# Single-head, single-tile steps in a new order with a table of PSUM banks, and row flags made on GpSimd

### What is the reference?

```
scores = einsum(q, k) * 384**-0.5 + adj + adj            # 12 heads of width 32
row_nonzero = any(scores != 0, axis=-1, keepdims=True)
scores = where(row_nonzero, scores, -inf)
p = nan_to_num(softmax(scores))
x = layernorm(x + (p @ v) @ Wo.T + bo)                   # part A
h = x
for l in range(2):                                       # part B
    m_left, m_right = h @ W_left[l].T, h @ W_right[l].T
    u = upper triangle and diagonal of h @ m_left.T, lower triangle of h @ m_right.T   (/ sqrt(384))
    e = exp(u) * adj
    ctx = e / (sum(e) + 1e-10) @ (h @ W_lin[l].T + b_lin[l])
    h = relu((ctx - mean) / (std + 1e-3) * ln_a[l] + ln_b[l])
out = layernorm(x + h)                                   # part C
```

### What does the change do?

All steps of part A's heads become steps of one head, and the steps XT, V, O, ht, lin, u, e and ctx steps of one tile or bank; every engine gets a new order. PSUM banks are taken from a table, and TensorE waits, for each use of a bank, for the last reader of the unit before it in that bank. `prob` and `pt` are indexed by head modulo 4. GpSimd makes the flag of a nonzero row, and the scaling multiplies by the reciprocal and by the flag.

```diff
         ORDERS = {
             "pe": [
-                ("XT",), ("QK", 0), ("QK", 1), ("ht", 0), ("m", 0, 0), ("QK", 2), ("S", 0), ("m", 0, 1),
-                ("m", 0, 2), ("S", 1), ("V",), ("u", 0), ("S", 2), ("lin", 0), ("T", 0), ("ctx", 0), ("S", 3),
-                ("T", 1), ("ht", 1), ("PV", 0), ("T", 2), ("S", 4), ("m", 1, 0), ("S", 5),
-                ("lin", 1), ("T", 3), ("m", 1, 1), ("m", 1, 2), ("PV", 1), ("T", 4), ("u", 1),
-                ("T", 5), ("PV", 2), ("O",), ("ctx", 1), ("AT",),
+                ("XT", 0), ("XT", 1), ("ht", 0, 0), ("QK", 0), ("ht", 0, 1), ("QK", 1), ("m", 0, 0),
+                ("m", 0, 1), ("lin", 0, 0), ("S", 0), ("S", 1), ("m", 0, 2), ("S", 2), ("S", 3), ("QK", 2),
+                ("u", 0, 0), ("u", 0, 1), ("T", 0), ("lin", 0, 1), ("S", 4), ("S", 5), ("T", 1), ("T", 2),
+                ("S", 6), ("ctx", 0, 0), ("ctx", 0, 1), ("S", 7), ("V", 0), ("V", 1), ("S", 8), ("T", 3),
+                ("S", 9), ("ht", 1, 0), ("ht", 1, 1), ("PV", 0), ("S", 10), ("T", 4), ("m", 1, 0), ("T", 5),
+                ("m", 1, 1), ("T", 6), ("m", 1, 2), ("T", 7), ("lin", 1, 0), ("S", 11), ("u", 1, 0),
+                ("lin", 1, 1), ("PV", 1), ("T", 8), ("T", 9), ("T", 10), ("T", 11), ("u", 1, 1), ("PV", 2),
+                ("O", 0), ("O", 1), ("ctx", 1, 0), ("ctx", 1, 1), ("AT",),
             ],
             "act": [
-                ("XT",), ("QK", 0), ("zc",), ("ht", 0), ("QK", 1), ("m", 0, 0), ("m", 0, 1), ("QK", 2),
-                ("m", 0, 2), ("S", 0), ("S", 1), ("u", 0), ("e", 0), ("lin", 0), ("T", 0), ("S", 2),
-                ("z", 0), ("T", 1), ("ht", 1), ("S", 3), ("PV", 0), ("T", 2), ("m", 1, 0), ("lin", 1), ("S", 4),
...
+                ("XT", 0), ("XT", 1), ("ht", 0, 0), ("zc",), ("QK", 0), ("ht", 0, 1), ("m", 0, 0), ("QK", 1),
+                ("lin", 0, 0), ("m", 0, 1), ("S", 0), ("m", 0, 2), ("S", 1), ("S", 2), ("QK", 2), ("S", 3),
+                ("u", 0, 0), ("u", 0, 1), ("T", 0), ("e", 0, 0), ("lin", 0, 1), ("e", 0, 1), ("S", 4), ("T", 1),
+                ("T", 2), ("S", 5), ("S", 6), ("z", 0), ("T", 3), ("ht", 1, 0), ("ht", 1, 1), ("S", 7),
...
             "pool": [
-                ("affine",), ("residual",), ("keep",), ("e", 0), ("ctx", 0), ("bo",), ("e", 1), ("O",),
-                ("ctx", 1), ("AT",),
+                ("affine",), ("residual",), ("any", 0), ("any", 1), ("keep",), ("e", 0, 0), ("e", 0, 1),
+                ("any", 2), ("ctx", 0), ("any", 3), ("any", 4), ("any", 5), ("bo",), ("e", 1, 0), ("e", 1, 1),
+                ("O",), ("ctx", 1), ("AT",),
             ],
         }
...
+        BANKS = {
+            0: [("S", 3), ("T", 1), ("S", 8), ("T", 5), ("T", 7), ("T", 8), ("PV", 2), ("O", 1)],
...
+            6: [("ht", 0, 1), ("m", 0, 1), ("u", 0, 0), ("ctx", 0, 1), ("m", 1, 0), ("lin", 1, 0), ("u", 1, 1),
+                ("ctx", 1, 0)],
...
+        def bank_free(pe, unit, ta, tb, first_a, first_b):
+
+            row = [s for s in ORDERS["pe"] if s in BANK and BANK[s] == BANK[unit]]
+            k = row.index(unit)
+            older = [(s, ta if s[0] in A_STEPS else tb) for s in reversed(row[:k])]
+            before_a = (tb if ta is None else None if first_a else ta - 1)
+            before_b = None if tb is None or first_b else tb - 1
+            older += [(s, before_a if s[0] in A_STEPS else before_b) for s in reversed(row)]
+            for s, t in older:
+                if t is not None:
+                    done, per, k = READ[s]
+                    pe.wait_ge(done, at(t, per, k))
+                    return
...
                     if name == "N":
                         g, = arg
                         hs = slice(2 * g, 2 * g + 2)
                         dve.wait_ge(s_exp, at(ta, 2 * HEADS, 4 * g + 4))
                         dve.reciprocal(rsum[:, hs, :], esum[:, hs, :]).then_inc(s_rec, 1)
                         dve.wait_ge(s_rec, at(ta, PAIRS, g + 1))
-
-                        dve.scalar_tensor_tensor(out=rsum[:, hs, :], in0=asum[:, hs, :], scalar=0.0,
-                                                 in1=rsum[:, hs, :], op0=ALU.not_equal,
-                                                 op1=ALU.mult).then_inc(s_rn, 1)
-                        dve.wait_ge(s_rn, at(ta, PAIRS, g + 1))
-                        for i in range(2):
+                        dve.wait_ge(s_any, at(ta, PAIRS, g + 1))
+                        for h in (2 * g, 2 * g + 1):
                             for n in range(NT):
-                                p = prob[:, g % 2, i, n, :]
-                                ins = dve.tensor_scalar(p, p, rsum[:, 2 * g + i, n:n + 1], None, ALU.mult)
+                                p = prob[:, h % PER, n, :]
+                                ins = dve.tensor_scalar(p, p, rsum[:, h, n:n + 1], any_[:, h, n:n + 1],
+                                                        ALU.mult, ALU.mult)
                             ins.then_inc(s_norm, 1)
...
+                    if name == "any":
+                        g, = arg
+                        hs = slice(2 * g, 2 * g + 2)
+                        if not first_a:
+                            pool.wait_ge(s_norm, at(ta - 1, HEADS, 2 * g + 2))
+                        wait_apart(pool, s_abs, at(ta, 2 * HEADS, 4 * g + 4))
+                        pool.tensor_scalar(any_[:, hs, :], asum[:, hs, :], 0.0, None,
+                                           ALU.is_gt).then_inc(s_any, 1)
```

More of the change, by code:

```diff
@@ L268, in adj_resnorm_kernel @@
[L268 to L274, removed]
@@ new lines, in adj_resnorm_kernel @@
+                ("any", 2), ("ctx", 0), ("any", 3), ("any", 4), ("any", 5), ("bo",), ("e", 1, 0), ("e", 1, 1),
+                ("O",), ("ctx", 1), ("AT",),
+            ],
+        }
+        READ = {}
+        for u in range(2):
+            READ["XT", u] = (xt_lo, 2, u + 1)
+        for m in range(HC):
+            READ["QK", m] = (qk_lo, HC, m + 1)
+            READ["PV", m] = (ot_lo, HC, m + 1)
+        for n in range(NT):
+            READ["V", n] = (v_out, NT, n + 1)
+            READ["O", n] = (o_sum, NT, n + 1)
@@ new lines, in adj_resnorm_kernel @@
+        for h in range(HEADS):
+            READ["S", h] = (s_neg, 2 * HEADS, 2 * h + 2)
+            READ["T", h] = (pt_out, HEADS, h + 1)
+        READ["AT",] = (at_done, 1, 1)
+        for l in range(LAYERS):
+            for u in range(2):
+                READ["ht", l, u] = (h_lo_s, 4, 2 * l + u + 1)
+                READ["lin", l, u] = (l_lo_s, 4, 2 * l + u + 1)
+                READ["u", l, u] = (u_mask, 4, 2 * l + u + 1)
+                READ["ctx", l, u] = (z_ready, 4, 2 * l + u + 1)
+            for u in range(HC):
+                READ["m", l, u] = (m_lo_s, 6, 3 * l + u + 1)
@@ new lines, in adj_resnorm_kernel @@
+        BANKS = {
[6 rows of a table added]
+                ("ctx", 1, 1)],
+            6: [("ht", 0, 1), ("m", 0, 1), ("u", 0, 0), ("ctx", 0, 1), ("m", 1, 0), ("lin", 1, 0), ("u", 1, 1),
+                ("ctx", 1, 0)],
+            7: [("ht", 0, 0), ("lin", 0, 0), ("lin", 0, 1), ("ht", 1, 0), ("m", 1, 2), ("lin", 1, 1)],
+        }
+        BANK = {unit: k for k, units in BANKS.items() for unit in units}
+        LATE_AFTER = {"pool": {}, "sp": {"QK": 2, "xres": 6}}
+        for eng in ("pe", "act", "dve"):
+            LATE_AFTER[eng] = {"QK": 2, "S": 1}
@@ new lines, in of @@
+        def of(unit):
+            return bank[BANK[unit]]
+        def bank_free(pe, unit, ta, tb, first_a, first_b):
[10 more added lines that the diff above has]
+                    return
@@ L459, in body @@
                         turn_slice(arg[0])
+                    unit = (name, *arg)
+                    if unit in BANK:
+                        bank_free(pe, unit, ta, tb, first_a, first_b)
+                        o = of(unit)
                     if name == "XT":
+                        u, = arg
                         pe.wait_ge(x_in, at(ta, 16, 16))
[L462 to L469, removed]
+                        for c in ((0, 1), (2,))[u]:
+                            for n in range(NT):
+                                mm = pe.transpose(o[:, (c % 2) * N + n * P:(c % 2) * N + (n + 1) * P],
+                                                  xin[:, n, c * P:(c + 1) * P], ident[:, :])
+                        mm.then_inc(xt_full, 1)
                     if name == "QK":
                         m, = arg
[L472 to L481, removed]
+                        first_hi = ((xt_hi, at(ta, 2, 1)), None, (xt_hi, at(ta, 2, 2)))
+                        first_lo = ((xt_lo, at(ta, 2, 1)), None, (xt_lo, at(ta, 2, 2)))
                         for half, w in enumerate((Q_, K_)):
@@ L509, in body @@
-                    if name == "T":
-                        g, = arg
-                        for i in range(2):
[L512 to L517, removed]
-                            for kt in range(NT):
-                                for n in range(NT):
```

(180 more changed lines are left out.)

345 lines of the change are left out of this document (99 added, 246 removed), and 25 rows, old and new, of tables (BANKS, ORDERS).

### Where does the old version spend its time?

How to read it: one execution, slowest core, us unless ns; L and a number is a source line. 1 busy time by engine, 2 the same in 40 slices (tenths; PEclk the granted TensorE clock), 3 DMA queues, 4 the chain that set the end, 5 groups by cost and what they waited for, 6 DMA issues and landing times.

```text
span 2238.2 us, 48650 instructions
## 1 busy us (share of the span) xinstructions
PE 1964.5 (88%) x14134; PEld 1809.7 (81%) x14134; DVE 1513.6 (68%) x5026; ACT 1447.4 (65%) x4703; POOL 442.2 (20%) x620
## 2 busy tenths in 40 slices
PE   4789989888989889899889898988898989998985
PEld 4588888878888888888878888888888888888875
DVE  4477776667776677776667677667777667777663
ACT  4477666677666677666667766667766667766652
POOL 0011221211221211221221222121122121122121
PEclk8699999999999999999999999999999999999997
DMA  6112222112222112222112222111222211222100
GB/s 166 54 41 60 68 68 54 48 46 55 68 68 53 47 50 54 68 68 63 44 47 50 68 68 68 43 50 43 68 68 68 50 47 39 68 68 68 44 25 9
DMA packets 132836, 128.80 MB, mean 58 GB/s; under 512 B 21954, under 2 KB 132804, under 8 KB 132804
## 3 DMA queue, kind: packets, MB, share of 16 engines
q1 hardware_dynamic: 132804, 128.42, 23.5%
HBM read 40.25 MB, written 12.58 MB: 24 GB/s over the span
## 4 chain that ended last, share of the span: by engine, by line
PE 49%; ACT 20%; issue 16%; DVE 9%; POOL 4%; SPq 1%; ACTq 1%; DMA 0%; DVEq 0%; POOLq 0%
PE bank L430 8%; PE bank L425 7%; ACT junk L688 7%; PE bank L426 7%; ACT prob L693 6%; PE bank L415 5%; PE bank L520 5%; PE bank L417 4%; PE bank L416 4%; PE bank L534 4%; ACT pt L703 3%; PE bank L505 2%; POOL ex L1050 2%; PE bank L573 1%; ACT cz L780 1%
## 5 line engine op out<-in xcount | busy, mean ns | idle before, releaser
L693 ACT ACTIVATE prob<-prob,nmax 128x256 f32<-128x256 f32 x768 | 380.3, 498 | 0.0
L688 ACT ACTIVATE junk<-prob 128x256 bf16<-128x256 f32 x768 | 309.6, 406 | 5.3 <-DVE nmax L866 3.6
L1050 POOL TENSOR_TENSOR ex<-ex,adjT 128x256 f32<-128x256 f32 x128 | 92.9, 747 | 1106.3 <-ACT ex L764 1106.3
L425 PE MATMUL bank<-h_hi,w_hi 128*128 128x256 f32 x1152 | 297.1, 287 | 16.4 <-ACT h_hi L727 15.0
L866 DVE CUSTOM_DVE_ANT_0 prob<-bank,adj_in 128x256 f32<-128x256 f32 x768 | 279.3, 420 | 39.2 <-PE bank L505 24.9
L426 PE MATMUL bank<-h_hi,w_lo 128*128 128x256 f32 x1152 | 290.3, 281 | 0.0
L749 ACT ACTIVATE m_hi<-bank 128x512 fp32r<-128x512 f32 x192 | 110.3, 592 | 231.2 <-PE bank L430 231.2
L883 DVE TENSOR_SCALAR prob<-prob,rsum 128x256 f32<-128x256 f32 x768 | 251.3, 390 | 6.8
L520 PE MATMUL bank<-ident,prob 128*128 128x128 f32 x1536 | 222.7, 291 | 36.2 <-DVE prob L883 36.2
L520 PEld LDWEIGHTS bank<-ident,prob 128*128 128x128 f32 x1536 | 187.6, 150 | 80.8 <-DVE prob L883 54.1
L920 DVE TENSOR_TENSOR m_lo<-bank,m_hi 128x512 fp32r<-128x512 f32 x192 | 132.0, 688 | 171.3 <-ACT m_hi L749 171.3
(11 more groups left out here) (128 smaller groups left out, 5040.3 us busy)
## 6 DMA issues: line engine op xcount, KB each, us to landing
stack<-qk_part SPq DMA_DIRECT2D x1152, 64.0 KB, 2.0
xin<-in_x_dram SPq DMA_DIRECT2D x32, 384.0 KB, 3.8
x<-in_x_dram SPq DMA_DIRECT2D x32, 384.0 KB, 3.5
out_dram<-cz SPq DMA_DIRECT2D x32, 384.0 KB, 2.5
adj_in<-in_adj_dram SPq DMA_DIRECT2D x32, 256.0 KB, 2.7
prob<-in_L_gnn_Wq_dram SPq DMA_DIRECT2D x3, 192.0 KB, 2.5
prob<-in_L_gnn_Wk_dram SPq DMA_DIRECT2D x3, 192.0 KB, 3.0
prob<-in_L_gnn_Wv_dram SPq DMA_DIRECT2D x3, 192.0 KB, 6.7
```

What stands on the lines that cost most here:

```text
L425: pe.matmul(o, lh, rh, start=k == 0, stop=False)
L688: act.activation(junk[:, n, :], prob[:, g % 2, h % 2, n, :], ACT.Abs, accum_out=asum[:, h, n:n + 1]).then_inc(s_abs, 1)
L693: act.activation(p, p, ACT.Exp, bias=nmax[:, h, n:n + 1], scale=-1.0, accum_out=esum[:, h, n:n + 1]).then_inc(s_exp, 1)
L1050: pool.tensor_tensor(ex[:, J, :], ex[:, J, :], adjT[:, J, :], ALU.mult).then_inc(u_adj, 1)
```

### How long did it take before?

| | before |
|---|---|
| median of 3 runs | 2248.4 us (2242.51 to 2249.2) |
| profiled execution, its own time | 2239.89 us |
| its span | 2238.2 us |
| TensorE matmul busy (PE) | 1964.5 us, 88% |
| TensorE weight load busy (PEld) | 1809.7 us, 81% |
| VectorE busy (DVE) | 1513.6 us, 68% |
| ScalarE busy (ACT) | 1447.4 us, 65% |
| GpSimd busy (POOL) | 442.2 us, 20% |
| mean granted TensorE clock | 0.965 |

### What did the forecast say?

The prediction took TensorE, with matmuls busy 88% of the span, to bound the kernel. It summed 2248 - 75 - 38 + 32 = 2167 us, with 2110 to 2235 us 8 times in 10.

### What happened to the run time?

New time over old: 0.9045, so faster.

| | before | after |
|---|---|---|
| median | 2245.45 us (2239.16 to 2249.2, 4 runs) | 2031.11 us (2028.28 to 2031.62, 4 runs) |
| ratio | | 0.9045 (95% interval 0.902 to 0.9071) |
| profiled execution, its span | 2238.2 us | 2029.3 us |
| mean granted TensorE clock | 0.965 | 0.982 |
| mean turn of the loop | 66.80 us | 60.25 us |

The mean turn is read between two transposes of xin 28 turns apart: (2097.26 - 226.97) / 28 before and (1904.79 - 217.80) / 28 after. The difference, 6.55 us, times 31 turns is 203 us, nearly the whole gain of 214 us.

A forecast was written before the change was run, and what follows sets the result against it.

The forecast's parts named there:

- can only win back the holes: TensorE: the change leaves the matmuls as they are, so gains come only from holes between them, three recurring ones totalling 166.5 us.
- The wait for the first layer's normalised rows: TensorE's transpose of the first layer's result waits for ScalarE's rows, 2.7 us a turn; 75 of 89.7 us should go.
- Waits for copied and for scaled probabilities: TensorE's products and transposes wait 40.6 + 36.2 = 76.8 us; single-head transposes between larger products should remove about half, 38 us.
- New waits: TensorE: x1's transposes wait for the layernorm, ht (0, 1) for a bank; estimated loss 1 us a turn, 32 us.
- The wait of ht (0, 1) for the bank that ctx (1, 0) holds: TensorE: ht (0, 1) needs that bank until ScalarE has read it; part of the estimated 32 us of new waits.
- The flags: Moving the row flag takes 49.1 us off VectorE's busy time; counted as no gain because VectorE has slack.
- The strongest way to a slower time: ScalarE's exponentials before bank-freeing copies delay TensorE 2 us a turn: 2269 us; slower by over 0.3% had chance 0.13.

### Why was the prediction wrong in its size?

The forecast was 2167 us with 2110 to 2235 us; the kernel took 2031.11 us, ratio 0.9045. TensorE bounds the kernel, as forecast, and most of the gain is holes closed between its unchanged matmuls. The forecast named 81 us of gain where 214 us came. Point by point:

- **The main cause of the outcome** is the new order together with its table of banks. With both put back, in otherwise the new code, the kernel took 0.9784 of the time before; with only the fixed banks of before for the attention's steps put back (and the scores of one head moved by one step, to fit them), 0.9626. Of the gain of 9.5 points, 7.4 need order and table: 1.6 come with the order on fixed banks, 5.8 more with the table. The mean turn went from 66.80 to 60.25 us.
- **The steps that failed** are three. The forecast said that the change "can only win back the holes", and so counted nothing for the time that the matmuls themselves take; that time fell by 39 us, most of it as the clock no longer fell. It took half of two waits that went almost whole (38 us where 71 us came). And it counted three waits out of six that recurred each turn (43 us left out). The bullets below take them one by one.
- **The wait for the first layer's normalised rows** was sized at 75 us of 89.7; 85 us of it went (5.0 us are left). The step was right. With the transpose put back right behind ctx the kernel took 0.9841 of the time before, 178 us more than with the change: the wait came back with 124.5 us, a wait of the heads' products for a bank grew from 4.0 to 23.8 us, and the matmuls were busy 54.9 us longer.
- **Waits for copied and for scaled probabilities**: the forecast took half of 76.8 us, 38 us. They fell to 0.9 and 4.8 us, so 71 us went. This term was undersized, for no reason in the rows: the halving was a guess.
- **The smaller recurring waits** were left out. Products waited for ScalarE's high parts of x (17.0 us) and of x1 (15.0 us), and ctx for the low part of h_lin (11.9 us). All three are gone but for 0.5 us: 43 us. They stood in the same list of waits as the three that were counted.
- **The clock** was left out. The forecast took 65.7 us for a turn, the length of the one turn that it read; the mean was 66.80 us. Before, waits of 2.5 to 2.6 us let the granted clock fall to the 1.2 GHz level in many turns (0.51 and 0.63 in two stretches of 2 us behind such a wait), and those turns took some 67.3 us in place of 65.7, with the same idle time: of two neighbours one had its matmuls busy for 59.42 us and the other for 60.82 us. Taken over the mean, (66.80 - 65.73) times 31 turns is 33 us. The busy time of all the matmuls fell by 39.0 us (1964.5 to 1925.5); that the 6 us above the 33 are the clock's too is not shown. With the transpose put back behind ctx, a wait of 3.86 us was followed by some 6 us at 0.5, for 2.4 us more in one turn and 1.4 us in its neighbour. The Trainium skill, "TensorE: Matmul & The Clock Gate", section "HAM oscillation — how this bites in real kernels", describes this: a matmul loop that waits in each step starts its next step at the low clock. This case's traces agree where the wait is 3.86 us; the same wait of about 2.5 us fell into either kind of turn. So the price of a hole is its length and a share of such a tail.
- **New waits** were sized at 32 us. The transposes of x1 wait 22.8 us for the layernorm and ctx 12.1 us for the low part of e, together 34.9 us. The first place is the one named. The second is not, so that the size came out right is partly luck: it is the ctx of the first layer, which waited 11.9 us for the low part of h_lin before. The wait of ht (0, 1) for the bank that ctx (1, 0) holds did not recur.
- **The flags** were counted as nothing, and that was right for the time: with them back on VectorE the kernel took 0.9005 (0.898 to 0.9031) of the time before, and a turn 60.43 us against 60.25. The reason given, that VectorE is relieved of 49.1 us, was incomplete: the scaling with two factors took 64 us more.
- **What the forecast did not see about PSUM**: it judged the order alone, and treated the banks only as a source of a new wait. With fixed banks the scores waited 97 times, 101.6 us in all, for VectorE to read the scores two heads back, and the kernel lost 130 of its 214 us. In the trace before that wait made 1.9 us in all; why the old order hardly had it was not looked into. The sum of the forecast holds no term for it.

The terms of the waits make 85 + 71 + 43 - 35 = 164 us, and TensorE's idle time fell by 170 us in the profiled executions (273.7 to 103.8). With the 39 us of busy time that is 203 of the 209 us between their spans; 6 us lie in small waits that were not followed up. The run with old order and old banks shows that 2.2 points of the 9.5 come without them, from finer waits and flags; which of the two in the old order was not tried.

The strongest way to a slower time, exponentials on ScalarE ahead of copies that free banks, did not come: the matmuls' wait for ScalarE's copies of probabilities went from 40.6 to 0.9 us.

### What carries over to other kernels?

When an engine at 88% is to gain from a reordering, add up all its recurring waits, the small ones too, and compare its busy time in turns in which its clock fell with turns in which it did not. Where the new order puts enough work between a result and its use, count the wait as gone: here 156 of the 166.5 us of the three largest went. Then look for what else the same step waits for, as the next wait can take the place of the one that went. An order and an assignment of buffers are one design: here the same order with the old banks kept well under half of the gain, and a plain rotation of the attention's banks in the old order cost 6% against its fixed banks. Check for every buffer who reads it last and where that reader stands in its own engine's order; a longer distance in TensorE's order was no substitute.

### What did the hardware show beyond this?

The scaling with two factors took longer than with one. The row of the scaling in the page after:

```profile
L882 DVE TENSOR_SCALAR prob<-prob,rsum,any_ 128x256 f32<-128x256 f32 x768 | 315.5, 472 | 7.0
```

The median of the scaling is 407 ns against 348 ns before, the mean 472 against 390, so the flag's move cost 64 us of VectorE's busy time and saved 49 us. With the flag back on VectorE and one factor, in the new order, the median is 349 ns and the mean 388 ns again, so the second factor makes the difference. VectorE's total rose from 1513.6 to 1551.9 us, more than these 15 us: its addition of the residual in the last part alone went from 33.3 to 60.9 us, at 952 ns in place of 561 ns each. With the flags back on VectorE it took 951 ns still, and with order and banks of before 561 ns, so this comes with the new order and not with the flags. None of this mattered at 76%. The mean lies above the median as some of the scaling operations were stretched: four took 1.38 us in all in one place and 2.23 us where the second timeline shows GpSimd adding bo to x from 1049.02 us on. VectorE's timeline after, then GpSimd's:

```profile
1045.98 1.38 DVE L882 TENSOR_SCALAR prob<-prob,rsum,any_ 128x256 f32<-128x256 f32 x4
...
1049.88 2.23 DVE L882 TENSOR_SCALAR prob<-prob,rsum,any_ 128x256 f32<-128x256 f32 x4
```

```profile
1049.02 1.97 POOL L1041 TENSOR_TENSOR x<-x,bo_row 128x384 f32<-128x384 f32 x2
```

No run took this overlap away, so that GpSimd's add is the reason is read from the overlap and not shown.
